# A hybrid attention block with a routed mixture of experts: routing groups of 14, 10 and 8 tiles, scatters placed in the first layer's last steps, and a final part that adds its sums into the residual in place

## The edit

The second group of tiles has 10 tiles and the third 8. The second group is chosen after step (7, 1), counted and placed after step (7, 3), where it was chosen and placed in the drain. GpSimd issues 2 + 2 scatters in the first step of the drain and 3 in each of the next three, then 2, 2 and the remaining 23. In the final part the matmul of the identity with the residual is gone: VectorE adds the PSUM sums into `xn1_all` in place (`s_added`), takes the statistics from there, and ScalarE normalises from there. The expert weights are transposed and the bias terms of three groups are started inside the attention loop; each gather has a semaphore for each of its two rows, and the four rounds of `ROUNDS` replace the chain of one deviation per group. The orders on ScalarE and VectorE are written out.

```diff
@@ -47,11 +47,12 @@
 LAST = 96
-GROUPS = [(0, 14), (14, 28), (28, 32)]
+GROUPS = [(0, 14), (14, 24), (24, 32)]
 REGION = B * T
...
 GATE = 4
-SHARED = 3
+ROUNDS = [(0, 5), (5, 6), (6, 7), (7, 8)]
+BANKS = 3
 assert LEAD + PASSES < NT
...
@@ -119,6 +120,11 @@
     return c - c // TAUS
+
+
+def round_of(n):
+
+    return sum(lo <= n for lo, _ in ROUNDS)
...
@@ -283,7 +288,8 @@
         cc_ps = yq_ps[:, :, 0:ORD * HALF].rearrange("p a (j w) -> p a j w", w=HALF)
-        a_ps = [d_ps[0], d_ps[1], t_ps[:, :, :]]
+        a_ps = [t_ps[:, :, :], d_ps[1], d_ps[0]]
+        cwt = x16[0:E, :, :].rearrange("p t c -> p (t c)").bitcast(F32).rearrange("p (n b c) -> p n b c", b=B, c=P)
         o_ps = p_ps[:, 3 * C:4 * C]
...
@@ -303,7 +309,7 @@
         s_scattered = sem("s_scattered")
-        s_gathered = [sem(f"s_gathered{n}") for n in range(TAUS)]
+        s_gathered = [[sem(f"s_gathered{n}_{k}") for k in range(2)] for n in range(TAUS)]
         s_up_in = [sem(f"s_up_in{i}") for i in range(2)]
...
@@ -570,20 +576,18 @@
-                for b in range(B):
-                    for k in range(2):
+                for k in range(2):
+                    for b in range(B):
                         nc.gpsimd.indirect_dma_start(yg[:, n, k, b * C:b * C + C], None, ybuf,
-                                                     bass.IndirectOffsetOnAxis(ap=slots[:, k, B * n + b:B * n + b + 1], axis=0)).then_inc(s_gathered[n], 16)
-
-            powers = [0]
-
-            def deviation(lo, hi):
-
+                                                     bass.IndirectOffsetOnAxis(ap=slots[:, k, B * n + b:B * n + b + 1], axis=0)).then_inc(s_gathered[n][k], 16)
+
+            def deviation(k):
+
+                lo, hi = ROUNDS[k]
                 tiles = slice(B * lo, B * hi)
...
                 nc.gpsimd.tensor_tensor(rstd2[:, 0, tiles], mv2[:, tiles, 1], eps2_sb[:, tiles], ALU.add).then_inc(s_rstd2, 1)
-                powers[0] += 1
-                pool.wait_ge(s_rstd2, 2 * powers[0] - 1)
+                pool.wait_ge(s_rstd2, 2 * k + 1)
                 nc.gpsimd.tensor_tensor(rstd2[:, 1, tiles], rstd2[:, 0, tiles], half_sb[:, 0:1].to_broadcast([P, B * (hi - lo)]), ALU.pow).then_inc(s_rstd2, 1)
...
@@ -594,26 +598,26 @@
                 step(Tile(6, n), 2, 1)
-            step(Tile(TAUS, 0), 2, 1)
-            step(Tile(TAUS, 1), 0, 1)
-            step(Tile(TAUS, 2))
-            step(Tile(TAUS, 3))
-            send(10)
+            step(Tile(TAUS, 0), 2, 2)
+            for n in range(1, 4):
+                step(Tile(TAUS, n), 0, 3)
+            send(2)
             step(Tile(TAUS, 4))
-            send(6)
+            send(2)
             step(Tile(TAUS, 5))
...
             pool.wait_ge(s_rows_out[1], 16 * (PASSES // 2))
-            for n in range(5):
+            for n in range(6):
                 gather(n)
-            deviation(0, SHARED)
-            for n in range(SHARED, TAUS):
-                if n + 2 < TAUS:
-                    gather(n + 2)
-                deviation(n, n + 1)
+            deviation(0)
+            gather(6)
+            deviation(1)
+            gather(7)
+            deviation(2)
+            deviation(3)
...
@@ -755,24 +759,23 @@
                 act.wait_ge(s_cw_transposed, n + 1)
-                after(act, s_bias_summed, n - 1)
-                nc.scalar.copy(cwt[:, n % 2, :, :], m_ps[n % 2][0:E, :, :]).then_inc(s_cw_copied, 1)
+                nc.scalar.copy(cwt[:, n, :, :], m_ps[n % 2][0:E, :, :]).then_inc(s_cw_copied, 1)
...
-                act.wait_ge(s_gathered[n], 16 * 2 * B)
                 for k in range(2):
+                    act.wait_ge(s_gathered[n][k], 16 * B)
                     for b in range(B):
...
-                act.wait_ge(s_shift2, n + 1)
+                act.wait_ge(s_shift2, round_of(n))
                 after(act, s_result, n - 1)
...
                     t = B * n + b
-                    nc.scalar.activation(y2[n % 2][:, b, :], a_ps[n % 3][:, b, :], ACT.Identity, scale=rstd2[:, 1, t:t + 1], bias=shift2[:, t:t + 1]).then_inc(s_normed, 1)
+                    nc.scalar.activation(y2[n % 2][:, b, :], xn1_all[:, t, :], ACT.Identity, scale=rstd2[:, 1, t:t + 1], bias=shift2[:, t:t + 1]).then_inc(s_normed, 1)
...
@@ -803,24 +806,35 @@
                     polynomials(c + 2)
-                if c >= NT - SHARED:
-                    cw_copy(c - NT + SHARED)
+                if c >= NT - 5 and c < NT - 1:
+                    cw_copy(2 * (c - NT + 5))
+                    cw_copy(2 * (c - NT + 5) + 1)
+                if c >= NT - 2:
+                    weigh_rows(c - NT + 2)
             oc_copy(NT - 1)
...
-            for n in range(SHARED):
+            for n in range(2, 5):
                 weigh_rows(n)
-            for n in range(SHARED, TAUS + 2):
-                if n < TAUS:
-                    cw_copy(n)
-                normalise(n - SHARED)
-                if n < TAUS:
-                    weigh_rows(n)
-                if n > SHARED:
-                    tangent(n - SHARED - 1)
-            normalise(TAUS - 1)
-            tangent(TAUS - 2)
-            tangent(TAUS - 1)
+            weigh_rows(5)
+            normalise(0)
+            normalise(1)
+            tangent(0)
+            tangent(1)
+            normalise(2)
+            normalise(3)
+            tangent(2)
+            weigh_rows(6)
+            tangent(3)
+            normalise(4)
+            tangent(4)
+            normalise(5)
+            weigh_rows(7)
+            tangent(5)
+            normalise(6)
+            tangent(6)
+            normalise(7)
+            tangent(7)
...
@@ -839,7 +853,7 @@
                 pe.wait_ge(s_masks, 16 * 9)
-                yt_copied.wait(pe, Tile(5, 0) if g == 0 else Tile(TAUS - 1, 3))
+                yt_copied.wait(pe, (Tile(5, 0), Tile(7, 0), Tile(7, 3))[g])
                 after(pe, s_counts_read, g)
...
@@ -1021,10 +1035,9 @@
                     step(Tile(t, k))
+            count(1)
             for n in range(6):
                 step(Tile(TAUS, n))
-                if n == 2:
-                    count(1)
             logits_ready.wait(pe, Tile(TAUS, 0))
...
@@ -1105,21 +1118,18 @@
-            def residual(n):
+            def bias_terms(n):
                 pe.wait_ge(s_cw_copied, n + 1)
-                after(pe, s_normed, B * (n - 2))
-                a = a_ps[n % 3]
-                nc.tensor.matmul(a, eye_sb[:, :], xn1_all[:, B * n:B * n + B, :], start=True, stop=False, skip_group_check=True)
+                after(pe, s_added, n - BANKS + 1)
                 for b in range(B):
-                    last = nc.tensor.matmul(a[:, b, :], cwt[:, n % 2, b, :], b2_sb[:, :], start=False, stop=False, skip_group_check=True)
-                last.then_inc(s_bias_summed, 1)
+                    nc.tensor.matmul(a_ps[n % BANKS][:, b, :], cwt[:, n, b, :], b2_sb[:, :], start=b == 0, stop=False, skip_group_check=True)
...
-                pe.wait_ge(s_weighted, 2 * B * (n + 1))
                 for k in range(2):
-                    last = nc.tensor.matmul(a_ps[n % 3], eye_sb[:, :], yg[:, n, k, :], start=False, stop=k == 1, skip_group_check=True)
+                    pe.wait_ge(s_weighted, 2 * B * n + B * (k + 1))
+                    last = nc.tensor.matmul(a_ps[n % BANKS], eye_sb[:, :], yg[:, n, k, :], start=False, stop=k == 1, skip_group_check=True)
                 last.then_inc(s_mixed, 1)
...
@@ -1147,22 +1157,23 @@
                 down(i, 3)
-                if c >= NT - SHARED:
-                    n = c - NT + SHARED
-                    if n == 0:
-                        pe.wait_ge(s_gelu, 2 * FB * PASSES)
-                        pe.wait_ge(s_y_copied, PASSES)
-                    turn_weights(n)
-                    residual(n)
+                if c == NT - 5:
+                    pe.wait_ge(s_gelu, 2 * FB * PASSES)
+                    pe.wait_ge(s_y_copied, PASSES)
+                if c >= NT - 5 and c < NT - 1:
+                    turn_weights(2 * (c - NT + 5))
+                    turn_weights(2 * (c - NT + 5) + 1)
+                if NT - 4 <= c < NT - 1:
+                    bias_terms(c - NT + 4)
+                if c == NT - 1:
+                    sum_rows(0)
             transpose_out(NT - 1)
...
-            for n in range(SHARED):
+            for n in range(1, TAUS):
                 sum_rows(n)
-            for n in range(SHARED, TAUS):
-                turn_weights(n)
-                residual(n)
-                sum_rows(n)
+                if n + 2 < TAUS:
+                    bias_terms(n + 2)
...
@@ -1377,15 +1388,16 @@
             place(0)
-            with dve.Fori(6, TAUS) as t:
+            with dve.Fori(6, 7) as t:
                 for k in range(4):
                     step(Tile(t, k))
+            for n in range(4):
+                step(Tile(7, n))
+                if n == 1:
+                    choose(1)
+            place(1)
             for n in range(6):
                 step(Tile(TAUS, n))
-                if n == 1:
```

(44 more changed lines are left out.)

## What the kernel has to compute

```python
xn = layernorm(x)                                   # layer 0
s = window_attention(xn)                            # 16 heads, window 64
g = silu(xn @ ternary(w).T * alpha + bias)
x = x + s * g
xn = layernorm(x)                                   # layer 1
s = chebyshev_attention(xn)                         # linear, cumulative over time
logits = xn @ router_w.T + router_b
topk_vals, topk_idx = top_k(logits, 2); topk_w = softmax(topk_vals)
out = 0
for e in range(8):
    cw = sum(where(topk_idx == e, topk_w, 0))
    out += (gelu(xn @ w1[e].T + b1[e]) @ w2[e].T + b2[e]) * cw
out = layernorm(out + xn) * ln_w + ln_b
x = x + s * silu(out)
```

## The kernel as it stood

| | before |
|---|---|
| time, median of 3 (lowest to highest) | 769.34 us (768.38 to 770.04) |
| the profiled execution | 769.16 us, span 767.4 us |
| busy: PE, DVE, ACT, POOL | 597.4, 583.7, 447.7, 431.7 us |
| 300 to 340 us (first layer), busy of 40 us | PE 34.45, DVE 32.86, ACT 22.77, POOL 33.31, granted clock 1.00 |
| 360 to 400 us (between the layers), busy of 40 us | PE 11.42, DVE 17.48, ACT 5.75, POOL 31.53, granted clock 0.51 |
| 680 to 740 us (final part), busy of 60 us | PE 41.71, DVE 19.21, ACT 27.08, POOL 44.14 |
| 740 to 767.4 us, busy | PE 7.76, DVE 17.81, ACT 10.94, POOL 3.73 |
| L503, scatter, on GpSimd | 64 x 1.00 us, from 242.7 us, the last starts at 413.1 us |
| L575, gather, on GpSimd | 64 x 0.98 us, the first starts at 645.5 us |

### Its profile

The page is one execution under the profiler, slowest core; times in us unless marked ns, Lnnn a source line. Parts: engine busy times, 40 slices in busy tenths (PEclk is TensorE's granted clock), DMA queues, the critical chain, the costliest instruction groups (busy, mean ns, idle before and its releaser), DMA issues.

```text
span 767.4 us, 22124 instructions
## 1 busy us (share of the span) xinstructions
PE 597.4 (78%) x7035; PEld 394.3 (51%) x7097; DVE 583.7 (76%) x1519; ACT 447.7 (58%) x1115; POOL 431.7 (56%) x693
## 2 busy tenths in 40 slices
PE   1899989989898898885145799999988987775780
PEld 0466666666566566563012466666666664332330
DVE  4688888888898778876279798878888889941447
ACT  1566556555565455552022799999999984252552
POOL 3235555555466778884774345454455543777841
PEclk9999999999998989998555899999999997586655
DMA  9999999920000000000131133333333321221211
GB/s 218 367 286 286 286 290 287 287 66 0 0 0 9 19 19 18 21 17 5 41 103 62 42 112 111 111 112 119 118 124 125 111 85 41 52 52 46 68 45 55
DMA packets 126474, 80.83 MB, mean 105 GB/s; under 512 B 10936, under 2 KB 117312, under 8 KB 126400
## 3 DMA queue, kind: packets, MB, share of 16 engines
q1 hardware_dynamic: 121264, 70.89, 30.9%
q0 software_dynamic: 5136, 9.02, 4.5%
HBM read 18.85 MB, written 49.55 MB: 89 GB/s over the span
## 4 chain that ended last, share of the span: by engine, by line
PE 28%; DVE 20%; ACT 18%; issue 18%; POOL 13%; DVEq 1%; DMA 1%; SPq 1%; ACTq 0%; POOLq 0%
POOL experts_sb L575 5%; PE m_ps L1084 4%; ACT rot L735 4%; ACT pexp L737 3%; PE p_ps L1038 3%; DVE mneg L1200 3%; ACT vd L737 3%; POOL xbuf L503 3%; PE e_ps L1122 2%; PE e_ps L1096 2%; DVE rot L1242 2%; ACT early L713 2%; PE p_ps L1061 2%; PE e_ps L886 1%; ACT vd L660 1%
## 5 line engine op out<-in xcount | busy, mean ns | idle before, releaser
L1200 DVE TENSOR_REDUCE mneg<-m_ps 128x4 bf16<-128x512 f32 x128 | 84.8, 683 | 16.1 <-PE m_ps L872 15.8
L627 ACT ACTIVATE pexp<-e_ps 128x512 f32<-128x512 f32 x128 | 73.2, 600 | 38.7 <-PE e_ps L905 36.6
L575 POOL DMA_INDIRECT experts_sb<-ybuf,slots x64 | 62.8, 982 | 28.2 <-issue 18.9
L1084 PE MATMUL m_ps<-xs,wb 128*128 128x512 f16 x276 | 75.7, 384 | 2.1 <-ACT xs L745 2.1
L503 POOL DMA_INDIRECT xbuf<-x,slots x64 | 64.3, 1004 | 16.6 <-issue 15.5
L1047 PE MATMUL yq_ps<-kv,tri_sb 128*128 128x360 f32 x128 | 52.4, 538 | 12.0 <-DVE pr L1454 9.1
L886 PE MATMUL e_ps<-early 128*128 128x256 bf16 x256 | 51.5, 282 | 7.1 <-DVE early L1285 6.4
L922 PE MATMUL yq_ps<-pexp,vd 128*32 128x128 f32 x512 | 51.0, 291 | 0.8 <-ACT pexp L627 0.3
L569 POOL TENSOR_TENSOR pexp<-rot,pexp 128x512 f16<-128x512 f32 x24 | 27.3, 1157 | 41.5 <-DVE kv L1429 25.8
L647 ACT COPY early<-t_ps 128x128 f32<-128x128 f32 x32 | 8.5, 266 | 69.5 <-PE t_ps L964 35.9
L902 PE MATMUL e_ps<-qt,early 32*64 32x128 f16 x512 | 45.5, 225 | 0.0
(11 more groups left out here) (225 smaller groups left out, 2020.9 us busy)
## 6 DMA issues: line engine op xcount, KB each, us to landing
xbuf<-zero_sb SPq DMA_DIRECT2D x71, 256.0 KB, 4.0
ybuf<-zero_sb SPq DMA_DIRECT2D x71, 256.0 KB, 3.7
wb<-experts_sb SPq DMA_DIRECT2D x46, 256.0 KB, 2.3
xs<-xbuf SPq DMA_DIRECT2D x23, 256.0 KB, 2.7
ybuf<-vd SPq DMA_DIRECT2D x23, 256.0 KB, 2.2
experts_sb<-in_experts_w SPq DMA_DIRECT2D x8, 512.0 KB, 6.8
x_all<-in_x SPq DMA_DIRECT2D x8, 256.0 KB, 5.5
xbuf<-x,slots POOLq DMA_INDIRECT x64, 2.3
```

The source lines that it names most:

```text
L575: nc.gpsimd.indirect_dma_start(yg[:, n, k, b * C:b * C + C], None, ybuf, bass.IndirectOffsetOnAxis(ap=slots[:, k, B * n + b:B * n + b + 1] ...
L627: nc.scalar.activation(pexp[:, j, :, :], e_ps[j % 2][:, :, :], ACT.Exp, scale=float(D) ** -0.5).then_inc(exp_ready.sem, 1)
L1084: last = nc.tensor.matmul(u_ps[f % 2], wb1[:, i % 2, f, a, :], xg16[:, i % 2, b, :], start=k == 0, stop=k == len(PARTS) - 1)
L1200: nc.vector.tensor_reduce(mneg[:, n.batch, j // 2, (j % 2) * NG:(j % 2) * NG + NG], m_ps[j % 2][:, :, :], AX.X, ALU.max, negate=True).then ...
```

## Expected

GpSimd was taken to set the pace in both places, with VectorE's gates setting the new end. About -2 us between the layers and -15 us in the final part led to 753 us, 746 to 760 in 8 of 10 cases.

## Timing with the edit

The kernel now needs 2.8% less time.

The changed kernel takes 748.8 us (747.97 to 750.13, 4 runs) where the kernel before took 769.69 us in the same session: a ratio of 0.9724 with a 95% interval of 0.9691 to 0.9758, so 18.6 to 23.8 us less. The forecast was 753 us, 746 to 760.

A forecast was written before the change was run, and what follows sets the result against it.

The forecast's parts named there:

- The final part: From the gathers to the end: gates begin at about 711 us, the last ends at 749.5 instead of 764.7: -15 us.
- VectorE's run of gates: End of the kernel: eight gates (29.2 us), three sums with statistics (6.5 us) and 2 us of waiting end at 749.5 us.
- the chain from the last gather: End of the kernel: landing, weighing, sum, statistics, deviation, normalising and gate end at 748 us, so VectorE sets the end.
- a cycle in which ScalarE, TensorE and VectorE take turns: Final part before the change: 10 us per tile, so the last tiles' statistics begin only at 749.21 us.
- The scatters: Between the layers: eight fewer ahead of the last tile save 10.1 us; ten more in four earlier steps cost 9.7 us.
- the forecast's 2 us: Between the layers: scatters, choosing and placing, and the larger last group together make the kernel 2 us faster.
- The term of choosing and placing: Between the layers: 8 us taken out, two thirds of the price, 5.5 us, kept in the busy steps it moves to.
- the larger last group: Between the layers: the larger last group costs 0.9 us.
- The strongest way to the slower side: Layer and final part: moved scatters cost 6 us net, waits in the fixed gate order: 774 us; slower had 0.02.

The follow-up runs named there:

- the routing alone: Kernel before with the new groups, steps, counts and scatters of the drain but the old final part: 766.56 us, ratio 0.9925.

## Review

### Why the prediction was right, and where its sum was off

The main cause of the measured 21 us is the new final part, in which VectorE runs its gates nearly back to back and no longer takes turns with ScalarE and TensorE: with the new final part alone, on the old routing, the kernel took 754.3 us, against 769.7 us before, and the time from the first gather to the end fell from 121.9 to 107.2 us (107.7 us in the full change). The routing part brings the experts forward by 7 us. Of these, by one profile each, 3.9 us come from a side effect, VectorE's loop cut in two, 3.0 us from the groups and nothing from the scatters (two profiles of one kernel differ by up to 2.6 us here): with the scatters put back in their old places the kernel took 748.6 us, the same as the full change.

**The final part, right in size, and in mechanism but for the last 2.3 us.** The forecast said that 15 us come off because gates start early and VectorE's run of gates, not the gathers, sets the end. Measured from the first gather, the first gate starts at 66.8 us (forecast 65.5) and the last ends at 105.1 us (forecast 104); the part gave 14.2 us. Between the gates VectorE stood idle for 4.2 us, where the forecast allowed 2 us. The waits of VectorE for TensorE's sums fell from 30.8 to 14.1 us; the 11.5 us of them that lay between the gates are gone, and those left lie ahead of the first gate. Leaving out the last eight gathers altogether brought only 2.3 us, the wait of VectorE inside the sixth gate (its tanh is queued on ScalarE behind the weighing of the last gathered rows), so VectorE's work is the floor, as was said, but the last gather still sets the end: the forecast had the chain from the last gather end 1.5 us before VectorE's run, and it ends 2.3 us after what that run would need. The forecast's own terms add up a little otherwise than it wrote: 711 + 29.2 + 6.5 + 2 is 748.7 us and not 749.5, the chain from the last gather 732 + 15.3 = 747.3 us and not 748, and 17 us off the 769.3 us before is 752.3 us and not 753.

**What in the final part did it.** The forecast named a cycle in which ScalarE, TensorE and VectorE take turns. Two things break it. The in-place sum alone, in the old orders, shortened the stretch from 121.9 to 116.6 us and the time to 764.5 us. The other 9 us came with the new orders and what was changed along with them: transposed weights and bias terms moved into the attention loop, a semaphore for each half of a gather, fewer and larger deviations. None of these was tried apart from the others. The new orders need the in-place sum: three PSUM banks cannot hold five groups, so the sums must be in the residual before five statistics can go ahead of the first gate (argued from the code, not tried apart). The removed matmul itself is worth nothing there: with it back in the changed kernel the stretch was 107.8 us instead of 107.7.

**The scatters, right.** The forecast weighed 10.1 us saved ahead of the last tile against 9.7 us paid in the steps before it. With the scatters put back, the last tile was scaled 129.4 us behind the first scatter, with them moved 129.5 us. The wait of 12.1 us became four waits of 1.3 to 3.6 us, 10.4 us in all. GpSimd issues scatters that stand behind one another 1.26 us apart in either place.

**What the forecast left out: VectorE's loop.** To place the second group behind tile (7, 3), the change cuts VectorE's loop over the last eight tiles and writes four steps out. The forecast gave that no price. In the kernel before, with only this cut made, the last tile was scaled 133.1 instead of 137.0 us and the first expert matmul came 177.0 instead of 180.9 us behind the first scatter, and the kernel took 767.4 us against 770.1 us on the same chip. These 3.9 us are the greater part of the 7 us by which the experts start earlier, against the forecast's 2 us. In one step of the loop VectorE's wait on its own result was 0.24 instead of 0.18 us, and TensorE stood at 1.2 GHz from 245 to 251 us (granted 0.50 to 0.52), where with the cut it did so for about 2 us (granted 0.50 from 248 to 250 us, 0.88 before and 0.77 after that). Which of the two costs the time was not tried.

**The term of choosing and placing, mis-sized by 1.4 us.** The forecast took 8 us out of the drain, charged 5.5 us in the steps ahead, because VectorE was 82% busy there, and 0.9 us for the larger last group: 1.6 us gained. With the loop's cut taken off, the groups gave 3.0 us (177.0 with the cut alone, 174.0 with the groups too, the scatters in their old places). The drain from its second scaling to the last fell by 6.4 us (339.18 to 378.34 us is 39.2 us with the cut alone, 32.8 us with the groups), the nine steps ahead grew from 96.4 to 99.1 us, 2.7 us, and the larger group cost 0.7 us. So two fifths of the price came along (2.7 of 6.4 us), not two thirds; each of these figures is from one profile. The choice stretches one step from 10.9 to 13.1 us; the placing hardly shows. With the cut alone VectorE waited 1.12 us for GpSimd's deviation at each of two scalings behind the place of the choice (318.60 and 329.38 us); with the groups too these waits are gone, so a part of the added work fell into them.

**Between the first expert matmul and the gathers** 1.7 us were gained that the forecast did not have. The runs do not show them to be an effect of the change: the time from the first to the last expert matmul was 209.6 us before and 207.9 us after, but 208.0 us with the old routing and 209.5 us in a run with the new one. TensorE's clock rises from 1.2 to 2.4 GHz at the first expert passes, a little earlier or later in the work (granted clock 0.56 from 425 to 430 us before, 0.71 already from 420 to 425 us after).

**The two parts are not a plain sum.** From the first scatter to the end the routing alone gives 3.5 us, the final part alone 15.9 us, both 22.9 us. With the routing alone the first gather came 8.5 us earlier, but the stretch behind it grew by 5.0 us: TensorE did its residual and bias matmuls at 1.2 GHz inside the attention loop, VectorE waited 5.7 us for it in the last step, and GpSimd's first deviation waited 5.2 us with all later gathers behind it. The same came with VectorE's loop cut alone and the old groups: of 5.3 us at the first gather 3.0 us were left at the end, with the same waits of 5.7 and 5.1 us. With the new final part the queue is not there. That TensorE's clock is what made it is argued from the rows. The forecast added the parts as if they did not meet. The strongest way to the slower side, 6 us net from the scatters and gates held by new waits, did not come: the net was 0.1 us and the gates' waits are 4.2 us in all.

### What to carry to other kernels

Where several engines take turns on one group at a time and each has a queue in fixed order, count their waits per group, and look for an order in which the engine with the most work runs its groups back to back; here the new orders, with what was changed along with them, gave 9 us, and the matmul that was removed nothing. When work is moved to another stretch, do not charge it by the busy share there: look whether the engine waits at that very place, and price what has to be taken apart to make room, such as a loop. Moving issues along the queue of the engine that issues them without a pause gains nothing, and clearing one chain completely only hands the wait to the other (11.7 us earlier on the last tile, and 13.7 us of waiting for the rows).

### What the runs showed of the hardware

A gather issued by GpSimd takes 0.95 us in most cases, but 1.0 to 1.4 us in many of those issued while VectorE ran its gates; the mean rose from 982 to 1002 ns, and the last eight start 1.44 us apart (seven intervals from 718.74 to 728.83 us) against 1.26 us in an undisturbed stretch. In the gates' stretch eight of 16 gathers took 1.14 to 1.40 us, and each of them started while VectorE ran an operation with both inputs in SBUF; the 23 gathers from 672.99 to 700.50 us, beside sums read from PSUM, statistics or an idle VectorE, took 0.94 to 0.96 us. The Trainium skill, page "SBUF — State Buffer", section "SBUF: two separate sides", says that a VectorE instruction with two inputs in SBUF contends with a GpSimd instruction that reads SBUF. The rows agree as far as the coincidence goes. The same section ties the delay of a DMA that GpSimd issues to VectorE's two-port modes, and reports none for `tensor_tensor`; the rows beside the gates (TENSOR_TENSOR and SCALAR_TENSOR_TENSOR) differ from this. No run here took the gates away to show the cause. The power on GpSimd takes 2.31 us for 12 columns and 3.57 us for 20, and 1.0 to 1.5 us for 4. A wait of VectorE on its own result read 0.24 us in a running loop and 0.18 us written out, and 3.9 us hung on cutting a loop of two turns. TensorE's clock went back to 1.2 GHz in the last steps of the attention loop, and how long it stayed there depended on the kernel: granted 0.50 from 650 to 670 us and 0.91 from 670 to 680 us before, 0.50 from 640 to 680 us with the routing alone.
